# A prologue in another order: loads, LN1 norms and value units of an adaLN block

## What was changed

Five things are done in one edit. The Wq load moves from the SyncE queue to the head of the ScalarE queue, and the loads of x chunks 1 to 3 and of everything behind them wait until x chunk 0 is there. Wv and Wo are loaded ahead of the later rope tables and have a semaphore of their own. TensorE turns Wq and Wk ahead of the modulation matmuls, and Wv and Wo ahead of projection 3. VectorE does all four LN1 norms ahead of `products(0)`. And `values(0)` to `values(3)` come around projection 4, the others between the later projections.

```diff
# loads, SyncE queue
             sp.dma_start(wmod_sb[:, :, 0:2 * D], wmod_rows[:, :, 0:2 * D]).then_inc(s_wm, 16)
-            load_qk_weights(sp, 0, Wq)
+            sp.wait_ge(s_x[0], 16)
+            load_x(sp, (2,))
             load_tables(sp, 0)
-            load_x(sp, (2,))
+            for w, src in ((2, Wv), (3, Wo)):
+                sp.dma_start(pw[:, w, :, :], src.rearrange("(r p) d -> p r d", p=P)).then_inc(s_wv, 16)
             for c in range(1, NC):
                 load_tables(sp, c)
-            for w, src in ((2, Wv), (3, Wo)):
-                sp.dma_start(pw[:, w, :, :], src.rearrange("(r p) d -> p r d", p=P)).then_inc(s_w2, 16)
# loads, ScalarE queue
             act.dma_start(pc[0:1, :], cond).then_inc(s_w, 16)
+            load_qk_weights(act, 0, Wq)
             load_qk_weights(act, 1, Wk)
# loads, GpSimd queue
-            pool.wait_ge(s_w, 32)
-            load_x(pool, (1,))
             pool.wait_ge(s_x[0], 16)
-            load_x(pool, (3,))
+            load_x(pool, (1, 3))
# TensorE: the turn of Wq and Wk goes ahead of modulation_columns(4, 0, 2 * KD); and
     def values(i):
-        if i >= 2:
+        if i == 0:
+            pe.wait_ge(s_pe_, 2)
+        if i < 2:
+            pe.wait_ge(s_te, 7 + i)
+        else:
             pe.wait_ge(s_vf, i - 1)
-        elif i == 0:
-            pe.wait_ge(s_pe_, 2)
-        else:
+        if i == 5:
             pe.wait_ge(s_pe_, 3)
             pe.wait_ge(s_mod, 2)
...
             project(2)
             turn_xhat(2)
-            project(3)
-            turn_xhat(3)
-            project(4)
-            pe.wait_ge(s_w2, 96)
+            pe.wait_ge(s_wv, 32)
             for w in (2, 3): ...                      # the turn of Wv and Wo
+            project(3)
+            turn_xhat(3)
+            values(0)
+            values(1)
+            project(4)
+            values(2)
+            values(3)
             pe.wait_ge(s_wmr, 16)
-            pe.wait_ge(s_te, 8)
+            pe.wait_ge(s_vf, 4)
             modulation_columns(7, 2 * KD, 2 * KD)
             project(5)
...
-            values(0)
+            values(4)
             early_maxima(2)
             project(6)
             early_maxima(2)
+            values(5)
+            early_maxima(2)
             project(7)
-            values(1)
             early_maxima(2)
-            values(2)
-            early_maxima(2)
-            values(3)
-            early_maxima(2)
-            values(4)
-            early_maxima(2)
-            values(5)
+            values(6)
+            early_maxima(4)
+            values(7)
             early_maxima(ROWS_AT[0] + 1 - FIRST_LOW)
-            values(6)
-            values(7)
             early_maxima(FIRST_EARLY - ROWS_AT[0] - 1)
# VectorE
             ln1_statistics(1)
+            ln1_statistics(2)
             ln1_norm(1)
-            ln1_statistics(2)
+            ln1_statistics(3)
             ln1_norm(2)
+            ln1_norm(3)
             products(0)
             products(1)
-            ln1_statistics(3)
             remainder(0)
-            ln1_norm(3)
             products(2)
```

More of the change, by code:

```diff
@@ L363, in adaln_block @@
         s_wmr = sem("other_modulation_weights_loaded")
-        s_w2 = sem("value_weights_and_masks_loaded")
+        s_wv = sem("value_and_output_weights_loaded")
+        s_w2 = sem("masks_and_biases_loaded")
         s_w3 = sem("slot_embeddings_loaded")
@@ L625, in _ @@
             last.then_inc(s_pt, 1)
+            pe.wait_ge(s_wqk, 64)
+            for w in range(2):
+                for k in range(KD):
+                    for r in range(2):
+                        last = tr(ps[:, w, (2 * k + r) * P:(2 * k + r + 1) * P], pw[:, w, r, k * P:(k + 1) * P], ident[:, :])
+            last.then_inc(s_pt, 1)
             pe.wait_ge(s_silu, 1)
@@ L638, in _ @@
             modulation_columns(4, 0, 2 * KD)
[L640 to L645, removed]
             def turn_xhat(c):
@@ L774, in _ @@
             modulation_columns(7, 2 * KD, 2 * KD, at=2 * KD)
+            pe.wait_ge(s_w2, 64)
             tr(ps[:, 7, 0:E * JH + KD], pb1[0:E * JH + KD, :], ident[0:E * JH + KD, 0:E * JH + KD]).then_inc(s_pt, 1)
@@ L1141, in _ @@
             modulated(1)
+            modulated(2)
             first_part(0)
[L1143 to L1157, removed]
             act.wait_ge(s_pt, 3)
@@ L1163, in _ @@
             last.then_inc(s_pe_, 1)
-            first_part(3)
+            second_part(0)
+            modulated(3)
+            first_part(1)
+            values(0)
+            second_part(1)
+            values(1)
+            first_part(2)
+            act.wait_ge(s_w2, 64)
+            nc.scalar.copy(maskb[:, :, :].rearrange("p r t -> p (r t)"), pmask)
+            nc.scalar.copy(maskTb[:, :, :], pmaskT.unsqueeze(1).to_broadcast([P, HG, P])).then_inc(s_id, 1)
+            second_part(2)
+            values(2)
+            first_part(3)
+            values(3)
+            act.wait_ge(s_w3, 32)
+            A(psg, psg, ACT.Identity, scale=float(D) ** 0.5).then_inc(s_psg, 1)
+            second_part(3)
+            first_part(4)
+            slot_squares(0)
             act.wait_ge(s_pt, 4)
             nc.scalar.copy(b1T[:, :], ps[:, 7, 0:E * JH + KD]).then_inc(s_pe_, 1)
-            second_part(3)
-            first_part(4)
+            second_part(4)
+            values(4)
+            first_part(5)
             slot_squares(1)
-            second_part(4)
-            values(0)
-            first_part(5)
+            second_part(5)
+            first_part(6)
+            values(5)
+            second_part(6)
             slot_squares(2)
[L1175 to L1180, removed]
             first_part(7)
-            values(4)
+            values(6)
             second_part(7)
             slot_squares(3)
-            values(5)
+            values(7)
             load_bias(act, 0)
-            values(6)
-            values(7)
             def evacuate(k):
@@ L1398, in _ @@
             ln1_deviation(2)
+            ln1_deviation(3)
             rotate(0)
-            ln1_deviation(3)
             rotate(1)
@@ L1601, in _ @@
             dve.wait_ge(s_modp, 3)
+            dve.wait_ge(s_pe_, 3)
             V.tensor_copy(modcol[:, 2 * KD:6 * KD, 0], ps[:, 7, P:P + 4 * KD]).then_inc(s_mod, 1)
```

## The program it belongs to

```python
# x (4, 2048, 256), c (4, 256), 16 heads of 16, E = 8 experts with S = 128 slots
mod = (silu(c) @ wmod).reshape(4, 6, 1, 256)
sa, ca, ga, sb, cb, gb = (mod[:, i] for i in range(6))
ga, gb = (sign(g) * max(|g|, 0.25) for g in (ga, gb))
h = layernorm(x) * (1 + ca) + sa                      # LN1
q, k, v = h @ Wq.T, h @ Wk.T, h @ Wv.T                # then rope on q and k
x = x + ga * (softmax(causal(q @ k.T / 4)) @ v @ Wo.T)
h = layernorm(x) * (1 + cb) + sb                      # LN2
xn, sn = rmsnorm(h), rmsnorm(slot_embeds)
logits = xn . sn
slots = softmax(logits over tokens).T @ xn
eo = gelu(slots @ w1 + b1) @ w2 + b2                  # for each expert
return x + gb * (softmax(logits over slots) @ eo)
```

## Where the time went without the edit

| what | before |
|---|---|
| time, median of 3 runs | 785.26 us (784.45 to 816.43) |
| the profiled execution, its time | 787.16 us |
| its span, slowest core (7) | 784.4 us; the eight cores 780.4 to 784.5 us |
| TensorE matmul busy (PE) | 751.0 us, 96% of the span |
| VectorE busy (DVE) | 540.0 us, 69% |
| ScalarE busy (ACT) | 418.4 us, 53% |
| GpSimd busy (POOL) | 105.3 us, 13% |
| granted TensorE clock, mean of a core | 0.955 to 0.993 |

### Its profile

How to read it: one execution, slowest core, us unless ns; L and a number is a source line. 1 busy time by engine, 2 the same in 40 slices (tenths; PEclk the granted TensorE clock), 3 DMA queues, 4 the chain that set the end, 5 groups by cost and what they waited for, 6 DMA issues and landing times.

```text
span 784.4 us, 11406 instructions; the slowest of 8 cores (780.4 to 784.5 us)
## 1 busy us (share of the span) xinstructions
PE 751.0 (96%) x4373; PEld 382.0 (49%) x4373; DVE 540.0 (69%) x1051; ACT 418.4 (53%) x799; POOL 105.3 (13%) x122
## 2 busy tenths in 40 slices
PE   3999989999999999999999999999999999999998
PEld 2456633434344434344343444453454444479986
DVE  3677589888888888888887888758269586810022
ACT  0264425555766677767766776656546665233210
POOL 3397400002300000000000000015035000000000
PEclk9877878888999999999999999999999999999999
DMA  7755500450009000055000020010000003448701
GB/s 192 245 163 162 164 2 1 79 86 2 2 12 153 29 1 2 2 81 85 1 2 2 16 94 1 2 28 14 1 15 0 1 0 108 170 152 254 229 14 40
DMA packets 32745, 51.16 MB, mean 65 GB/s; under 512 B 2752, under 2 KB 27835, under 8 KB 31979
## 3 DMA queue, kind: packets, MB, share of 16 engines
q1 hardware_dynamic: 30100, 38.49, 15.5%
q10 hardware_dynamic: 2304, 10.91, 8.0%
q0 software_dynamic: 288, 1.05, 0.5%
HBM read 41.65 MB, written 7.54 MB: 63 GB/s over the span
## 4 chain that ended last, share of the span: by engine, by line
PE 86%; DVE 7%; ACT 3%; DMA 2%; issue 1%; ACTq 1%; SPq 0%; POOL 0%
PE ps L834 16%; PE ps L814 13%; PE ps L724 10%; PE ps L996 7%; DVE pm L1547 6%; PE ps L944 5%; PE ps L669 5%; PE ps L1064 4%; PE ps L734 4%; PE ps L1078 4%; PE ps L750 2%; PE ps L879 2%; DMA R<-in_L_attn_Wq_dram 2%; PE ps L818 2%; ACT R L1203 2%; PE ps L713 2%
## 5 line engine op out<-in xcount | busy, mean ns | idle before, releaser
L1547 DVE TENSOR_REDUCE pm<-ps 128x1 f32<-128x512 f32 (+4 forms) x640 | 342.3, 602 | 65.3 <-PE ps L724 38.9
L1203 ACT ACTIVATE R<-ps 128x512 f32<-128x512 f32 (+1 forms) x560 | 291.4, 596 | 166.9 <-PE ps L814 99.9
L814 PE MATMUL ps<-R 99*128 99x512 bf16 (+3 forms) x640 | 211.1, 356 | 3.5 <-ACT R L1203 2.6
L724 PE MATMUL ps<-R 96*128 96x512 bf16 x384 | 146.8, 396 | 3.1 <-DVE pm L1547 2.1
L834 PE MATMUL ps<-R 128*17 128x512 f32 (+3 forms) x1280 | 136.5, 546 | 0.0
L814 PEld LDWEIGHTS ps<-R 99*128 99x128 bf16 x640 | 61.1, 99 | 57.5 <-ACT R L1203 30.4
L724 PEld LDWEIGHTS ps<-R 96*128 96x128 bf16 x384 | 37.4, 99 | 74.8 <-DVE pm L1547 39.8
L834 PEld LDWEIGHTS ps<-R 128*17 128x17 f32 x1280 | 29.9, 98 | 72.7 <-issue 45.3
L996 PE MATMUL ps<-R 128*128 128x512 f32 x128 | 57.5, 598 | 0.0
L1381 POOL CAST negp<-negm 128x16 bf16<-128x16 f32 x16 | 3.1, 196 | 387.1 <-DVE negm L1566 387.1
L818 PE MATMUL ps<-maskTb,identb 128*128 128x128 bf16 (+2 forms) x176 | 44.0, 250 | 0.0
(11 more groups left out here) (156 smaller groups left out, 837.2 us busy)
## 6 DMA issues: line engine op xcount, KB each, us to landing
R<-in_L_ffn_w_dram SPq DMA_DIRECT2D x16, 1024.0 KB, 8.0
R<-q_parts ACTq DMA_DIRECT2D x3, 768.0 KB
R<-k_parts ACTq DMA_DIRECT2D x3, 768.0 KB
q_parts<-R SPq DMA_DIRECT2D x4, 512.0 KB, 3.5
k_parts<-R SPq DMA_DIRECT2D x4, 512.0 KB, 3.0
R<-in_L_attn_x_dram SPq DMA_DIRECT2D x1, 2048.0 KB, 9.9
R<-q_parts ACTq DMA_DIRECT2D x3, 512.0 KB
R<-k_parts ACTq DMA_DIRECT2D x3, 512.0 KB
```

Source lines behind the costliest of these rows:

```text
L724: last = mm(ps[:, bank, :], qt(4 * c + r), kt(4 * kc, 4), start=True, stop=True)
L814: last = mm(bank[:, i * w:(i + 1) * w], kst[g % 2][0:BROWS, h0 + i, j * P:(j + 1) * P], qst[g % 2][0:BROWS, h0 + i, (c + 1) * CH - w:(c + ...
L1203: A(Eb[s % ESLOTS][:, h0:h0 + n, 0:w], ps[:, u % NST, 0:n * w].rearrange("p (n w) -> p n w", n=n), ACT.Exp, scale=SCALE).then_inc(s_ex, 1)
L1547: mx = lambda o, i: V.tensor_reduce(o, i, AX.X, ALU.max)
```

## A guess before measuring

TensorE was taken to bound the kernel from about 200 us, so only prologue time could be won: 6 us from earlier products(2) plus 0.5 us from value units, 785.3 - 6.5 = about 778.8 us, range 773.5 to 785.

## Measured

The edit cost 1.5% of the run time.

The changed kernel takes 798.0 us (median of 4 runs) against 785.64 us for the kernel before on the same chip: 1.0154 times as long, 95% interval 1.014 to 1.0168; the ratio leaves out one slow run of each kernel (903.68 and 816.43 us). The profiled execution took 798.82 us, with spans of 785.3 to 796.9 us on the eight cores.

What follows compares the result with a forecast made beforehand.

Steps and rivals of the forecast that it cites:

- A gain of 0.5 us "for value units that fill TensorE's wait before projection 4": TensorE before projection 4: value units fill its wait there, counted as 0.5 us won.
- GpSimd's rope work sets the pace behind this: Behind products(2): GpSimd's rope paces, starts only 1.5 us earlier with fewer gaps, so 6 of 7.5 us count.
- Behind this the order of maxima and scores is as it was.: After the rope stage: maxima and scores keep their old order, so the 6.5 us gain is carried on.
- First projection 3.7 us earlier.: Prologue on TensorE: query weights land first, modulation weights then bind; first projection starts near 18.3 in place of 21.98 us.
- Products(2) 7.5 us earlier, of which 6 us were counted.: VectorE: LN1 work of chunk 3 moves ahead of the first products; products(2) come near 33 in place of 40.56 us.
- The gain or loss is carried to the end.: From the rope stage to the kernel's end: the 6.5 us won early stays won, 785.3 to about 778.8 us.
- The way to the slower side, x chunks landing late.: Loads: if the last x chunk comes near 25 us, norms and products come some 4 us late, giving about 789.5 us.

## Afterwards

### Why the prediction was wrong

The forecast was 6.5 us less, 778.8 us; the change cost 12.4 us. Products(i) below is VectorE's first step of rope for projection i of q or k, which GpSimd's rotation waits for; values(i) is a projection of 256 tokens to v, which rope does not need.

The main cause: values(2) to values(5) and two maxima were written ahead of the last projections in TensorE's list, so products(5) to products(7) came late, GpSimd's rope work stood idle, and the first score unit started 9.2 us later on the mean of eight cores; the kernel ended 9.1 us later on that mean. With the value units, the maxima and ScalarE's list back in their old order, and the new loads and norms left in, the kernel took 0.9988 times the time of the kernel before (0.9975 to 1.0001). With that part alone put into the old kernel it took 1.0156 (1.0134 to 1.0178), all of the measured 1.0154. With values(2) to values(5), ScalarE's copies of them and two maxima put behind projection 7, and the rest of the change left in, it took 1.004 (1.0028 to 1.0052). What each piece costs by itself, the value units, the waits that came with them and the lower clock behind those waits, was not taken apart further.

Step by step:

- **A gain of 0.5 us "for value units that fill TensorE's wait before projection 4".** This is the step that turned the sign: between products(4) and the first score unit the kernel lost 7.8 us (39.8 before, 47.6 after). Only two of the units stand in front of projection 4. Four more stand between projections 4 and 7, each some 1.8 to 1.95 us, with two more maxima. On core 5 the stretch from projection 4 to projection 7 grew from 19.45 to 27.51 us. The work is not new, but before the change these four units and two maxima stood behind projection 7, where no rope work waits for them, and only values(0) stood ahead of it. TensorE's list is kept: projection 5 waited behind the modulation matmuls, and these waited 1.00 us for ScalarE to copy values(3) out of the bank that they write. The Trainium skill, "TensorE: Matmul & The Clock Gate", section "The mechanism", says that matmuls start and end strictly in program order. The trace agrees: no projection passes a value unit that is written ahead of it.
- **"GpSimd's rope work sets the pace behind this".** Right, and it should have priced the step above. On core 5 GpSimd worked without a gap from the third rope on, about 5.5 us a projection; after the change it waited 3.73, 2.17 and 4.45 us for products(5) to products(7), 10.35 us in all. A chain that another engine paces has no room for work in front of its supplier.
- **"Behind this the order of maxima and scores is as it was."** Wrong in a detail that cost time: two maxima moved in front of projection 7. Each needs a bank that VectorE empties after products(6), so projection 7 came to wait for VectorE, and products(7) started 9.5 us behind products(6) on the mean of the cores, where it was 5.0 us. With projection 7 alone moved ahead of values(5) and these maxima the kernel took 1.0114 times the old time (1.0085 to 1.0142).
- **First projection 3.7 us earlier.** It started at 19.9 us on core 7 (22.0 before), and on average at 23.3 us, 0.4 us later than before. The modulation weights were not what bound: the turn of Wq and Wk waits for both of these weights, which held it to 16.6 to 17.5 us on five of the cores; before, it began at 17.3 to 20.9 us on all eight. The modulation matmuls, 3.4 us, used to run during that wait and now run after it. With loads and this turn put back the ratio was 1.0149 (1.013 to 1.0167): the new loads as a whole are worth nothing that shows.
- **Products(2) 7.5 us earlier, of which 6 us were counted.** This is the second step that failed: they came 0.4 us later on average, and products(4) 1.4 us later. The norm of chunk 3 did leave the gap between products(1) and products(2) (the remainder that stays in it takes 1.2 us, not 1.6), but a wait for ScalarE filled it. Products(2) stand behind the first remainder in VectorE's list, the remainder needs ScalarE's first rope part, and this was written behind the evacuation of chunk 2, which waits for a turn on TensorE. On core 5 that part (L1123) began at 42.67 us, while the rotated data lay ready at 37.4:

```profile
41.34 1.45 ACT L1117 ACTIVATE R<-ps,modcol 128x512 f32<-128x512 f32 x2 [4.23 <-PE ps L655]
42.67 1.04 ACT L1123 CAST R<-R 128x1024 bf16<-128x1024 f32 x1
```

  With ScalarE's list, the value units and the maxima in their old order products(2) came 5.3 us behind products(1), against 9.4 us, and 3.6 us earlier than in the kernel before (traces from two chips); but at the end the mean of the cores was only 2.0 us ahead of the kernel before on the same chip, and the time of the slowest core some 0.1%. So 6 us was too much even where the norm's place did what was meant.
- **The gain or loss is carried to the end.** Right: 9.2 us at the first score unit, 9.1 us at the end.
- **The way to the slower side, x chunks landing late.** The direction came about by another way. No statistics of chunks 1 to 3 waited for x on any core. Products(0) did come 2.8 us later, but the four norms ahead of them are not needed for that: with the norms at their old places they still started at 30.1 us, with the loads and the turn of Wq and Wk at their old places at 30.2 us, and with both at their old places at 27.3 us. In the first case the statistics are late already, as VectorE's copy of the modulation columns stands ahead of them and its matmuls now run behind the turn of Wq and Wk. Neither brought the time back: with the norms at their old places the kernel took 1.015 (1.0125 to 1.0174).

### What to carry to other kernels

When work that nobody waits for is moved into an engine's gaps, find the engine that paces the stage, and count everything that ends up ahead of what feeds it, down to the last piece it is fed. Moving single feeders forward helps little: with projections 5 and 7 brought ahead of value units the kernel still took 1.0144, since the units then stood in front of projection 6. Filler belongs behind the last feeder: with four of the units put there the kernel took 1.004. Whether a gap as long as the filler would hold it as well was not tried.

### What the runs showed of the hardware

- VectorE was slowed by GpSimd's rope work. Before the change the norm of chunk 3 ran while GpSimd computed, and its four instructions took 5.09 us on core 7; with the norms ahead of rope they did not meet GpSimd's rope instructions. One norm instruction in the two kernels (ns, min/median/max):

```profile
L1497 DVE TENSOR_SCALAR R<-R,mv,rstd x32: 401/408/2211, 10.1 to 579.7; 128x256 f32<-128x256 f32 x32
```

```profile
L1499 DVE TENSOR_SCALAR R<-R,mv,rstd x32: 399/406/506, 11.6 to 583.7; 128x256 f32<-128x256 f32 x32
```

  The longest took 2211 ns before and 506 ns after. The Trainium skill, "SBUF — State Buffer", section "Terms", says that VectorE and GpSimd share a port pair, and that the one that loses it is blocked for the whole instruction of the other. The trace agrees with that: each long norm on core 7 began some 0.1 us after a rope instruction of GpSimd and ended some 0.15 us after it, 1.36 us beside one of 1.3 us and 2.21 us beside a third rope part of 2.18 us. In the changed kernel with the norms back at their old places, where GpSimd's third rope part came only as the last of them ended, they took 0.40 to 0.41 us each. And the one that comes first is not slowed: in the changed kernel GpSimd's powers for chunks 2 and 3 began while norms ran, the norms kept 0.40 to 0.41 us, and the powers took 1.24 us in place of 1.01 to 1.04 and ended within 0.05 us of the last norm. The 3.7 us saved on VectorE bought no time, as products(2) then waited for ScalarE's first rope part.
- TensorE's clock fell behind the new waits. On core 5 projection 5 took 5.38 us after the change and 3.68 us both before and in the kernel with values(2) to values(5) put behind projection 7; the granted clock from 60 to 80 us was 0.88 in place of 0.99, and from 62 to 65 us it was 0.50, that is 1.2 GHz. From 79 to 82 us, in projection 7, it was 0.50 again. Ahead of the slow projection TensorE had waited 1.00 us for ScalarE and run sixteen matmuls of one column; with the four units behind projection 7 it ran the same sixteen with no wait in front, and the projection kept its 3.68 us, the time at 2.4 GHz. This holds on all eight cores: 5.32 to 6.55 us with the wait, 3.68 us without. A wait does not always do it: before the change TensorE waited 1.26 us ahead of projection 4 on core 5, and that took 3.67 us. So the clock made the wait dearer than it looks, but why it falls behind one wait and not another is not shown.
- Before the change cores 2 and 7 were granted 0.81 and 0.80 of the clock on the mean from 60 to 200 us and cores 0 and 5 0.96, yet all eight end within 4.1 us of each other (780.4 to 784.5). TensorE is busy 134.9 of these 140 us on cores 2 and 7, 118.6 and 121.3 us on cores 0 and 5: most of what the slower clock costs went into time in which TensorE stands idle on the others.
